# Mixture-of-experts steps: second products two steps behind the first instead of one

**Profile.** One profiled execution on the slowest core, in us unless ns is written; L12 is line 12 of the kernel. 1 busy time (PEld: TensorE's weight loads), 2 busy tenths in 40 slices (PEclk: granted clock), 3 DMA queues, 4 the chain that ended last, 5 costly groups with the idle time before them and its releaser, 6 DMA issues.

```text
span 638.7 us, 19486 instructions
## 1 busy us (share of the span) xinstructions
PE 501.8 (79%) x6151; PEld 464.2 (73%) x6151; DVE 358.1 (56%) x1249; ACT 381.7 (60%) x1121; POOL 295.5 (46%) x319
## 2 busy tenths in 40 slices
PE   3998988999506046989989969999999998889700
PEld 3885878999506024989879969989999887889700
DVE  3634668999688993555465645422246552222156
ACT  4643326777434674676887847756666657676503
POOL 4000000000052715745777776477757777776522
PEclk9998987999755557999999989999999999899955
DMA  8935000000500013754656665566688866577372
GB/s 257 262 81 238 4 2 3 0 0 0 231 33 1 1 83 107 199 167 137 181 167 184 179 221 147 165 190 188 178 273 272 268 178 169 150 208 221 104 263 66
DMA packets 55743, 92.24 MB, mean 144 GB/s; under 512 B 10352, under 2 KB 27120, under 8 KB 55152
## 3 DMA queue, kind: packets, MB, share of 16 engines
q1 hardware_dynamic: 45424, 72.35, 37.4%
q0 software_dynamic: 10240, 18.89, 10.3%
HBM read 78.07 MB, written 17.37 MB: 149 GB/s over the span
## 4 chain that ended last, share of the span: by engine, by line
PE 52%; DVE 21%; issue 7%; DMA 7%; ACT 6%; POOL 4%; DVEq 3%; SPq 0%; ACTq 0%; POOLq 0%
PE bank L2089 17%; PE bank L2082 16%; DMA value<-xd,early 4%; DVE shared L1182 2%; PE bank L1683 2%; DVE shared L1174 2%; POOL value L571 2%; DMA shared<-yd 2%; POOL yd L577 2%; PE bank L2074 2%; DVE early L1632 1%; PE bank L1996 1%; PE bank L1701 1%; DVEq L1632 1%; DVE early L1439 1%
## 5 line engine op out<-in xcount | busy, mean ns | idle before, releaser
L903 ACT ACTIVATE value<-bank,shared 128x128 f32<-128x128 f32 x632 | 180.1, 368 | 102.6 <-PE bank L2082 97.9
L2089 PE MATMUL bank<-shared,value 128*128 x1264 | 173.9, 281 | 8.1 <-ACT value L903 4.1
L2082 PE MATMUL bank<-early,shared 128*128 x1264 | 174.0, 282 | 2.5 <-ACT early L911 1.8
L2089 PEld LDWEIGHTS bank<-shared,value 128*128 128x128 f32 x1264 | 155.4, 194 | 16.3 <-issue 14.9
L2082 PEld LDWEIGHTS bank<-early,shared 128*128 128x128 f32 x1264 | 156.9, 195 | 5.4 <-issue 5.0
L577 POOL DMA_INDIRECT yd<-early x128 | 128.8, 1006 | 64.0 <-DVE early L1632 37.4
L571 POOL DMA_INDIRECT value<-xd,early x128 | 125.0, 977 | 57.1 <-issue 35.0
L1632 DVE SCALAR_TENSOR_TENSOR early<-bank,value,early 128x128 f32 x158 | 55.4, 351 | 139.2 <-PE bank L2089 115.8
L544 POOL TENSOR_TENSOR early<-early,xn 128x512 f32<-128x512 f32 x5 | 8.2, 1645 | 184.9 <-ACT early L777 184.9
L2074 PE MATMUL bank<-ident,value 128*128 128x128 f32 x128 | 36.2, 286 | 15.5 <-DMA value<-xd,early 15.2
L911 ACT ACTIVATE early<-bank 128x128 f32<-128x128 f32 x128 | 37.2, 294 | 9.9 <-PE bank L2074 9.9
(11 more groups left out here) (314 smaller groups left out, 707.7 us busy)
## 6 DMA issues: line engine op xcount, KB each, us to landing
shared<-w1b SPq DMA_DIRECT2D x158, 258.0 KB
w1b<-in_w_t SPq DMA_DIRECT2D x1, 4096.0 KB, 17.9
shared<-col_dram SPq DMA_DIRECT2D x1, 4096.0 KB, 13.3
shared<-in_w_t SPq DMA_DIRECT2D x1, 4096.0 KB, 12.1
att<-yd SPq DMA_DIRECT2D x8, 512.0 KB, 4.8
xd<-xnT SPq DMA_DIRECT2D x2, 1280.0 KB, 5.9
value<-xd,early POOLq DMA_INDIRECT x128, 3.3
yd<-early POOLq DMA_INDIRECT x128
```

The source lines that it names most:

```text
L903: ins = act.activation(hT[:, i % 2, tok(c)], bank[2 + i % 2][:, tok(c)], ACT.Gelu, bias=w1_now[:, i % WR, F + c:F + c + 1])
L2082: ins = mm(bank[2 + i % 2][:, tok(c)], w1_now[:, i % WR, tok(c)], x_now, start=True, stop=True)
L2089: ins = mm(bank[6 + i % 2][:, 0:D], hT[:, i % 2, tok(c)], w2_sb[:, bass.ds(e, 1), c, :] .rearrange("p a d -> p (a d)"), start=(c == 0), st ...
```

**Starting point.**

- time, median of 3 runs (lowest to highest): 641.24 us (640.39 to 643.3)
- profiled execution: its own time, its span: 640.4 us, 638.7 us
- TensorE matmul busy: 501.8 us (79%)
- VectorE busy: 358.1 us (56%)
- ScalarE busy: 381.7 us (60%)
- GpSimd busy: 295.5 us (46%)
- first products, line 2082, 1264 matmul passes: 174.0 us, 282 ns each
- second products, line 2089, 1264 matmul passes: 173.9 us, 281 ns each
- Gelu, line 903, 632 instructions: 180.1 us, 368 ns each

**Reference program.**

```python
logits = -dist2 + jnp.einsum('bld,ed->ble', x, rw) + rb
topv, topi = jax.lax.top_k(logits, TOP_K)
w = jax.nn.softmax(topv, axis=-1)
hidden = jax.nn.gelu(jnp.einsum('bld,efd->blef', x, w1) + b1, approximate=False)
exp_out = jnp.einsum('blef,edf->bled', hidden, w2) + b2
sel = jnp.take_along_axis(exp_out, topi[..., None], axis=2)
fused = jnp.sum(w[..., None] * sel, axis=2)
```

**Modification.**

`hT` gets three buffers instead of two and lies in a part of `shared` behind the ring of first weights, no longer in `value`. The second product of step i - 2 is done in step i, and VectorE adds the results of step i - 3 in its step i. The Gelu waits for the second product of three steps before instead of two.

```diff
--- before.py
+++ after.py
@@ -247,7 +247,8 @@
             return valf[:, work[0] - width:work[0]]
 
         xg = of_work(XR * XW).rearrange("p (a d) -> p a d", a=XR)
-        hT = of_work(2 * F).rearrange("p (a f) -> p a f", a=2)
+        HR = 3
+        hT = shared[:, WR * WB:WR * WB + HR * F].rearrange("p (a f) -> p a f", a=HR)
         own_f = of_work(SLOTS * 2 * E)
         own = own_f.rearrange("p (a n) -> p a n", a=SLOTS)
         zero_r = attf[:, 3 * TOPK * YW + TE:3 * TOPK * YW + 2 * TE]
@@ -898,9 +899,9 @@
 
             def gelu(i):
                 act.wait_ge(up_ps, i + 1)
-                freed(act, down_ps, i - 1)
+                freed(act, down_ps, i - HR + 1)
                 for c in range(FC):
-                    ins = act.activation(hT[:, i % 2, tok(c)], bank[2 + i % 2][:, tok(c)], ACT.Gelu,
+                    ins = act.activation(hT[:, i % HR, tok(c)], bank[2 + i % 2][:, tok(c)], ACT.Gelu,
                                          bias=w1_now[:, i % WR, F + c:F + c + 1])
                 ins.then_inc(h_ready, 1)
 
@@ -1638,18 +1639,18 @@
             for g in range(brought(0) // GRP):
                 bring(g)
             for i in range(IALL):
-                if i - 2 == NI:
+                if i - 3 == NI:
                     dve.wait_ge(exp_ready, 2)
-                e = expert(dve, i - 2) if i >= 2 else None
+                e = expert(dve, i - 3) if i >= 3 else None
                 for g in range(brought(i) // GRP, brought(i + 1) // GRP):
                     bring(g)
-                if i >= 2:
-                    y_add(i - 2, e)
+                if i >= 3:
+                    y_add(i - 3, e)
                 if i < NI:
                     prepare(i)
                 else:
                     finish(i)
-            for i in (IALL - 2, IALL - 1):
+            for i in range(IALL - 3, IALL):
                 y_add(i, expert(dve, i))
 
             def cut_stats(c):
@@ -2086,7 +2087,7 @@
                 pe.wait_ge(h_ready, i + 1)
                 freed(pe, y_ready, i - 1)
                 for c in range(FC):
-                    ins = mm(bank[6 + i % 2][:, 0:D], hT[:, i % 2, tok(c)], w2_sb[:, bass.ds(e, 1), c, :]
+                    ins = mm(bank[6 + i % 2][:, 0:D], hT[:, i % HR, tok(c)], w2_sb[:, bass.ds(e, 1), c, :]
                              .rearrange("p a d -> p (a d)"), start=(c == 0), stop=(c == FC - 1))
                 ins.then_inc(down_ps, 1)
 
@@ -2095,9 +2096,9 @@
             for n in range(brought(0)):
                 rows_T(n)
             pe.wait_ge(gT_ready, 5)
-            before, e, after_e = None, None, expert(pe, 0)
+            before, last, e, after_e = None, None, None, expert(pe, 0)
             for i in range(IALL):
-                before, e = e, after_e
+                before, last, e = last, e, after_e
                 up(i, e)
                 if i + 1 == NI:
                     pe.wait_ge(exp_ready, 2)
@@ -2105,12 +2106,13 @@
                     after_e = expert(pe, i + 1)
                 for n in range(brought(i), brought(i + 1)):
                     rows_T(n)
-                if i >= 1:
-                    down(i - 1, before)
+                if i >= 2:
+                    down(i - 2, before)
                 if i < NI:
                     prepare(i)
                 else:
                     finish(i)
+            down(IALL - 2, last)
             down(IALL - 1, e)
```

**After the run.** New time over old: 1.0078, so slower.

The changed kernel takes 645.52 us (median of 12 runs, 642.98 to 649.18) against 640.78 us for the kernel before on the same chips: a ratio of 1.0078, with a 95% interval of 1.0056 to 1.0101. It is slower by 4.7 us, and by the interval by 3.6 to 6.5 us. The profiled execution took 645.7 us, with a span of 643.8 us.

A forecast was written before the change was run, and what follows sets the result against it. The prediction took GpSimd's chain of scatters and gathers to pace each half, with TensorE waiting for it. A delay of 4.2 us less 2.6 us saved gave +1.6 us, so 642.8 us, range 638.5 to 646.5 us.

The forecast's parts named there:

- What bounds the stage: Expert stage: GpSimd needs 2.58 us per tile, TensorE 1.90 us per step; GpSimd's chain, started by step 15's result, paces each half.
- The waits for activations: TensorE's second products in the expert stage: 4.1 us in 5 waits removed, those behind each start absorbed in waits for gathers.
- the delay at the second half's start: Step 15's result, which starts GpSimd's chain, comes one step, about 2.1 us, later in each half; twice is +4.2 us.
- the savings set against it: Expert stage: 2.6 us saved, from before the first start, between the halves and at the end.
- 1.5 us saved ahead of the first wait: Before the first half's start of GpSimd's chain: 1.5 us of the 4.1 us of activation waits saved.
- 0.4 us between the halves: Between the two halves of the expert stage: 0.4 us saved.
- 0.7 us at the end: End of the expert stage: 0.7 us saved, as the last activation hides behind another second product.
- the likeliest case: Whole kernel: within 0.5% of the kernel before, chance 0.52, with 642.8 us predicted.
- The prediction's way to a slower end: Nothing saved ahead of both starts, longer gather waits lower TensorE's clock: +4.2 and about 1.5 us, 647 us.

**Why the prediction was right about the way and too small in size.**

**The main cause.** The kernel is 4.7 us slower (645.52 against 640.78 us), mainly because each half's first scatter waits longer for its results, and GpSimd's in-order queue carries the delay to the last gather, for which TensorE waits. In the profiled executions the wait ahead of the first scatter went from 7.51 to 10.67 us in the first half and from 3.21 to 6.73 us in the second. That GpSimd's lead is what was lost is supported from both sides: with the scatter of a tile put behind the gather of 29 tiles on instead of 28, the changed kernel took 641.51 us; with 27, and nothing else altered, the kernel before took 644.69 us (it took 640.18 us beside these two). The trace of the second half shows it most cleanly: from its first gather to TensorE's last first product it took 186.80 us before, 188.91 us after, and 186.79 us after with 29. In the first half the first scatter came 2.29 us later, but what this cost there the traces do not resolve. A second, smaller cause is at the end: behind the last first product the new order took 5.72 us instead of 4.77 us, with either lead.

**What bounds the stage: right.** The prediction held that GpSimd needs 2.58 us for a tile's scatter and gather while TensorE needs 1.90 us for a step, that its lead is bounded by the wait for the results of 16 steps, and that this wait anchors all gathers behind it. After the change GpSimd keeps the same pace: 70 operations from the second half's first scatter to its last gather, 1.30 us from start to start.

**The waits for activations: right, and worth nothing.** The 4.1 us that second products waited for the Gelu are gone from the trace, while TensorE's wait for gathered tiles rose from 15.2 to 19.6 us. The change removed a wait on an engine that had to wait for another one anyway. (The rise itself is not sharp: with the three buffers alone, in the old order, this wait was 12.2 us.)

**The first step that failed: the delay at the second half's start.** The prediction took the delay at each half's first scatter as one step, 2.1 us, and twice that as +4.2 us. In the first half this was near: 2.29 us. In the second it was 3.47 us, because the prediction forgot where in VectorE's step the addition stands. Counted from the half's first gather, the second product came 2.04 us later, a step, and the addition another 1.43 us later behind its product, because three steps behind instead of two puts it into one of the steps (every fourth) in which VectorE first brings in four gathered tiles and waits for a transpose of the same step. With the addition put ahead of that work, it followed its product as closely as before, and the half's first scatter came 0.87 us earlier, but the kernel still took 645.46 us: TensorE's waits for additions rose from 3.5 to 7.3 us. What that part alone is worth is therefore not settled.

**The second step that failed: the savings set against it.** The prediction counted 1.5 us saved ahead of the first wait, 0.4 us between the halves and 0.7 us at the end. Ahead of the first wait the gather that hangs on TensorE's progress came 0.86 us earlier. At the end 0.95 us were lost instead: the prediction saw that the last activation hides behind another second product, but not that this product then stands behind the last first product, where three second products follow instead of two. The wait for the last Gelu (0.44 us) was moreover replaced by one for an addition (0.32 us). What lies between the halves is not resolved: with only the three buffers in place it took 166.43 us from the first half's first gather to the second's, against 169.26 us in the kernel before, in the same order of work, so that single executions vary there by more than the term.

**The sum.** The prediction's +1.6 us, no real change as the likeliest case, stands against a measured +4.7 us (3.6 to 6.5 us). The way was right and 645.52 us lies within the range of 638.5 to 646.5 us, but the likeliest case was wrong. The spans of the two profiled executions differ by 5.1 us. The second half, where single executions agree well (191.57 and 191.72 us with the old order), accounts for 3.06 us of this: 2.11 us up to the last first product and 0.95 us behind it. From the first half's first gather to the second's the difference is 0.64 us, of a stretch that varies by more. Ahead of the first gather it is 1.58 us, which the change does not explain: that gather came at 242.61 to 246.34 us in the six profiled executions, latest in the kernel before with a distance of 27, which alters only GpSimd's later queue.

**What was ruled out, and what was not.** The activations' new place and third buffer are not the main cause: alone they took 641.19 us, with the ratio's interval (0.9998 to 1.0060) reaching from no cost to a small one, and 191.72 us for the second half. Nor is the new order on TensorE the main cause, which stands unchanged in the 641.51 us of the kernel with more lead; but that kernel is still slower than the one before (by the interval 0.09 to 0.57%), and the 0.95 us at the end belong to the order. The prediction's way to a slower end, that longer waits for gathers also lower TensorE's clock, did not show: from 260 to 600 us the mean granted clock was 0.98 of full before and 0.99 after, nearly all of it the upper of the two levels (2.4 GHz). Not tried was a lead of 29 in the kernel before.

**What to carry to other kernels.**

Putting a consumer one step further behind can cost a step of lead where another engine's queue waits for its results; look for the in-order queue that holds both the loads ahead and the stores behind, and try widening its distance together with the pipeline (here 28 to 29 tiles took back some 3 of 5 us). Count what stands behind the last step as well: a deeper pipeline leaves more to drain (here 0.95 us). Before a wait is removed, ask what the engine will wait for next: here 4.1 us of waits for activations went and the kernel gained nothing. And when an operation moves by a step, read what stands ahead of it in its new step, on its own engine.

**What the runs showed that was not expected.**

The first half of the expert steps varies from execution to execution far more than the second. With the old order it took 169.26 us and, with three buffers, 166.43 us, while the second half took 191.57 and 191.72 us. A term of 1 us in that half can't be read from one pair of traces. The second half's drain, by contrast, is the same to 0.01 us in every profiled execution of an order: 4.76 to 4.77 us in the old one, 5.72 us in the new one. And GpSimd's pace hardly depends on the mix: gathers alone start 1.25 us apart (281.18 and 282.43 us, with a lead of 29), scatters and gathers in turn 1.27 to 1.29 us (from 504.06 to 506.62 us, after the change).
